# Turning Y and projecting it at other places of a self-attention turn, in a one-core decoder layer

## What was changed

TensorE's `turn_y` moves from the end of slot 1 to slot 2, behind the score matmuls and ahead of `sum_keys`, where `project` stood. `project` moves behind slot 2's `sum_keys`. ScalarE's copy of the turned rows moves from the head of slot 2 to behind its squares. In the expert stage a small copy of VectorE becomes a multiply and a maximum with the same result.

```diff
@@ TensorE, a_slot
                 if j == 2 and there(2):
-                    project(u - 2)
+                    turn_y(u - 2)
                 if j == 3 and there(0):
...
                     turn_x(u + 1)
                 if there(-((j - 3) // TB)):
                     sum_keys(u, j)
-                if j == 1 and there(2):
-                    turn_y(u - 2)
+                if j == 2 and there(2):
+                    project(u - 2)
@@ ScalarE, a_slot
                 k = TB * u + j
-                if j == 2 and there(2):
-                    copy_yT(u - 2)
                 if there(-((j - 2) // TB)):
                     exponentials(u, j)
...
                     act.activation(pair_sq[:, j % 2, 1024:SQ], PS[:].rearrange("p a b -> p (a b)")[:, 1024:SQ], ACT.Square
                                    ).then_inc(pair_ready, 1)
+                if j == 2 and there(2):
+                    copy_yT(u - 2)
                 if j == 3 and there(0):
                     copy_xT(u + 1, 1 - parity)
@@ VectorE, keep_ids of the expert stage
-                step(dve.tensor_copy(w_rows[:, j % KD, :], xu[j % XD][:, :, D + 1]))
+                weights = xu[j % XD][:, :, D + 1]
+                step(dve.scalar_tensor_tensor(w_rows[:, j % KD, :], weights, 1.0, weights, ALU.mult, ALU.max))
```

## What the kernel has to compute

```python
q, k, v = (bitlinear(x, w).reshape(B, S, 16, 8) for w in (wq, wk, wv))
scores = jnp.einsum('bshd,bstd->bsht', q, k) / 8 ** 0.5
attn = jax.nn.softmax(scores, axis=-1)
ctx = jnp.einsum('bsht,bstd->bshd', attn, v)
ctx = jnp.swapaxes(ctx, 1, 2).reshape(B, S, D)     # Y in the kernel
x = _layernorm(x + bitlinear(ctx, wo))
...
x = _layernorm(x + cross_attention(ctx_1024, x))
x = _layernorm(x + mixture_of_8_experts_top_2(x))
```

## The kernel as it stood

| | |
|---|---|
| time, median of 3 runs | 773.68 us (771.25 to 774.13) |
| profiled execution, its own time | 774.11 us |
| its span | 772.4 us |
| TensorE matmul busy | 617.1 us (80%) |
| TensorE weight load busy | 529.9 us (69%) |
| VectorE busy | 563.4 us (73%) |
| GpSimd busy | 480.0 us (62%) |
| ScalarE busy | 471.6 us (61%) |
| chain that ended last, share of the `sum_keys` matmuls | 10% |
| one turn of the self-attention loop (windows of the trace) | 22.7 to 23.0 us |
| of it TensorE matmul and VectorE busy, mean of 94.4 to 208.7 us | 21.1 us, 21.4 us |

### Its profile

How to read it: one execution, slowest core, us unless ns; L and a number is a source line. 1 busy time by engine, 2 the same in 40 slices (tenths; PEclk the granted TensorE clock), 3 DMA queues, 4 the chain that set the end, 5 groups by cost and what they waited for, 6 DMA issues and landing times.

```text
span 772.4 us, 19357 instructions
## 1 busy us (share of the span) xinstructions
PE 617.1 (80%) x6308; PEld 529.9 (69%) x6308; DVE 563.4 (73%) x1708; ACT 471.6 (61%) x966; POOL 480.0 (62%) x655
## 2 busy tenths in 40 slices
PE   1578999999897779999999999987876898977500
PEld 0367787787896668888888878876754677766500
DVE  3988999999965676778878787865556354478765
ACT  4665888888845467777676767754232344445524
POOL 6267777778862655546777776835447445566653
PEclk9999999999999599999999999999978799999855
DMA  6511121211224333433110000002111222442141
GB/s 182 187 15 21 22 25 24 24 20 24 38 79 151 123 138 140 183 137 133 34 34 17 30 18 25 17 24 70 53 59 57 81 71 66 121 134 65 42 129 54
DMA packets 113106, 55.39 MB, mean 72 GB/s; under 512 B 70624, under 2 KB 103840, under 8 KB 113024
## 3 DMA queue, kind: packets, MB, share of 16 engines
q1 hardware_dynamic: 103984, 25.46, 14.6%
q10 hardware_dynamic: 4496, 19.02, 6.3%
q0 software_dynamic: 4544, 9.84, 3.8%
HBM read 21.25 MB, written 33.05 MB: 70 GB/s over the span
## 4 chain that ended last, share of the span: by engine, by line
PE 51%; DVE 18%; issue 12%; ACT 9%; another core or an unknown queue 3%; POOL 3%; DMA 2%; SPq 1%; ACTq 0%; DVEq 0%; POOLq 0%
PE PS L1191 14%; PE PS L988 10%; PE PS L1099 5%; PE PS L1109 4%; DVE PS L1890 3%; DVE W_raw L2265 2%; PE PS L1299 2%; PE PS L1158 2%; DMA W_raw<-in_L_ffn_W_dram 2%; DVE bn L1843 1%; PE PS L1297 1%; PE PS L1282 1%; PE PS L1157 1%; ACT W_raw L1550 1%
## 5 line engine op out<-in xcount | busy, mean ns | idle before, releaser
L988 PE MATMUL PS<-prod,ident 128*128 128x144 f32 x1024 | 137.7, 294 | 8.8 <-DVE hctx L1870 8.5
L988 PEld LDWEIGHTS PS<-prod,ident 128*128 128x128 f32 x1024 | 132.0, 196 | 16.6 <-issue 9.4
L759 POOL TENSOR_TENSOR prod<-prod,v 128x2048 f32<-128x2048 f32 x32 | 117.5, 3673 | 33.2 <-ACT prod L1394 33.2
L1191 PE MATMUL PS<-W_raw 128*72 128x128 f32 x1024 | 131.0, 284 | 8.9 <-issue 4.9
L1191 PEld LDWEIGHTS PS<-W_raw 128*72 128x72 f32 x1024 | 117.2, 149 | 13.9 <-issue 7.5
L879 POOL DMA_INDIRECT ys<-W_raw,ids x78 | 77.5, 993 | 68.3 <-ACT W_raw L1626 40.8
L2153 DVE TENSOR_REDUCE m<-PS 128x8 f32<-128x1024 f32 x64 | 77.9, 1217 | 43.7 <-PE PS L1109 43.7
L2265 DVE SCALAR_TENSOR_TENSOR W_raw<-PS,W_raw 128x512 f16<-128x512 f32 x78 | 51.0, 685 | 63.8 <-ACT W_raw L1616 37.1
L819 POOL DMA_INDIRECT xs<-Y,spot_u x64 | 64.3, 1004 | 25.9 <-issue 15.0
L1890 DVE TENSOR_REDUCE PS<-pair_sq 128x128 f32<-128x1024 f32 x64 | 75.0, 1218 | 0.0
L1550 ACT ACTIVATE W_raw<-PS 128x1024 f32<-128x1024 f32 x64 | 65.8, 1028 | 14.8 <-remote 11.3
(11 more groups left out here) (320 smaller groups left out, 1552.6 us busy)
## 6 DMA issues: line engine op xcount, KB each, us to landing
xs<-pad ACTq DMA_DIRECT2D x16, 1152.0 KB, 4.6
Y<-xs SPq DMA_DIRECT2D x39, 144.0 KB
W_raw<-ys SPq DMA_DIRECT2D x16, 256.0 KB
W_raw<-in_L_ffn_W_dram SPq DMA_DIRECT2D x1, 2048.0 KB
shuffle<-hctx SPq DMA_DIRECT2D x32, 64.0 KB, 3.0
Y<-shuffle SPq DMA_DIRECT2D x32, 64.0 KB, 1.8
cs<-in_ctx_dram SPq DMA_DIRECT2D x8, 256.0 KB
out_dram<-W_raw SPq DMA_DIRECT2D x8, 256.0 KB, 2.3
```

Source lines behind the costliest of these rows:

```text
L759: pool.tensor_tensor(rows[:, :, 0:D].rearrange("p t (d h) -> p t d h", d=HD), a.broadcast_to((P, H, HD, H)), v.broadcast_to((P, H, HD, H)) ...
L988: last = pe.matmul(PS[:, 6, 0:TC], ident[:], prod2[:, i % 2, TC * t:TC * (t + 1)], start=(t == 0), stop=(t == H - 1))
L1191: last = pe.matmul(PS[0:HO, 7, a * P:(a + 1) * P], v_frame[:, i % 2, a, HO * n:HO * (n + 1)], PT[:, i % 2, 8 * a + n, :], start=(n == 0), ...
```

## On the chip

Change in run time: +2.3%.

| | before | after |
|---|---|---|
| time, median of 10 runs | 774.44 us (771.25 to 776.78) | 792.44 us (788.58 to 795.49) |
| ratio after to before | | 1.0228, 95% interval 1.0199 to 1.0257 |
| profiled execution, its own time | 774.11 us | 792.03 us |
| its span | 772.4 us | 790.3 us |

A forecast was written before the change was run, and what follows sets the result against it. In the steady self-attention turns TensorE and VectorE were taken as nearly tied. Six turns of 2.3 us, the 0.35 us won already counted, add 14 us, less a little for a later stage: 787.0 us, range 782.5 to 790.0.

The forecast's parts named there:

- the wait for the rounded Y: End of slot 1: TensorE's 1.58 us idle gets covered in slot 2, but GpSimd's product leaves about 0.35 us a turn.
- the add then waits: Slot 2: VectorE's residual add waits from 132.74 to about 135.1 for the projection, moving slot 3 by 2.3 to 2.4 us.
- the sum: Whole loop: six turns of 2.3 us make 14 us, with a little taken off for a later stage.
- a later stage may absorb a little of the wait: Behind the loop: a later stage may absorb some of the 14 us; a little was taken off, no size given.
- the expert stage's changed copy: Expert stage: the copy costs 0.16 us in 39 places with VectorE waiting around it, so changing it brings nothing.

The follow-up runs named there:

- the add that didn't wait: The kernel after, but in the loop's turns VectorE's residual add reads the rounded Y from SBUF instead of the projection: 779.64 us, ratio to before 1.0089.

## Review

### Why the prediction was too low

The main cause of the 18.0 us is the late projection. VectorE's residual add comes right behind slot 2's scores in VectorE's order; the projection that it reads now stands behind TensorE's 4.2 us of sums, so VectorE stands still 2.3 to 2.4 us in each of the six turns, 14.1 us in all, where it waited for nothing. The rest is TensorE's clock, which falls behind the idle time that this wait causes: 8.3 us in the traced execution, where a later stage took 3.9 us less. Moving the projection alone made the kernel before slower by 2.6% (793.07 us); with the projection and ScalarE's copy of the turned rows put back in the kernel after, it took 772.32 us, the time of before.

- That the wait for the rounded Y could be covered, but that GpSimd's product lets only 0.35 us of a turn be won: right in what is won. The wait fell from 1.58 to 0.60 us, and slot 2's sums came 0.33 us earlier, after waiting 0.70 us for that product.
- That the add then waits from the end of its scores to the end of the projection, and that slot 3 moves by 2.3 us in each of six turns, about 14 us, with nothing to give it back within the turn: right in mechanism and size. With TensorE kept busy by six matmuls a turn, the loop was 13.74 us longer than before, 2.29 us a turn.
- **The step that failed is the sum, which stopped at that wait: it took the matmuls behind a new idle time at their old length.** TensorE stands idle 1.73 us ahead of slot 3's sums, and in five of six turns of the profiled execution these took 5.83 us in place of 4.16, at a granted clock of 0.71 instead of 1.00. That is 5 x 1.67 = 8.3 us, and 13.7 + 8.3 is the loop's excess of 22.07 us. With the idle time filled by useless matmuls all six took 4.16 us and the kernel 786.74 us, 5.7 less than after the change. The price could have been read from the kernel before: ahead of the loop the same 32 instructions took 5.86 us behind 2.56 us of idle time.
- That a later stage may absorb a little of the wait: nothing shows it. With the wait alone, TensorE's idle time being filled, the start of the cross-attention took 55.6 us as before, and all behind it 473.10 us against 473.06. After the change that start did take 3.9 us less, 51.6 us in place of 55.6, at a higher granted clock (0.95 against 0.88 in its longer piece). It was as short (51.1 us) with the projection alone moved, the other kernel in which the clock fell under slot 3's sums, and took 55.6 to 55.7 us in the traces of all four kernels in which it didn't. Whether the one follows from the other is open; no run was made for it.
- That the expert stage's changed copy is worth nothing: right. It takes 151 ns where it took 158, and all that follows the cross-attention's start took 473.13 us against 473.06.

So 13.7 of wait and 8.3 of clock less 3.9 given back make 18.1 us by the windows, against 17.9 us between the spans; the part ahead of the loop was 0.3 us shorter. The forecast of 787.0 us is close to what the wait alone costs (786.74 us with the clock kept up), though partly by luck: the little that it took off for a later stage was not given back there. Its range ended below the measured 792.44 us because no term for the clock stood in it.

### What to carry to other kernels

When a producer moves behind a long piece of work on its engine, look at the order of its consumer's engine: what stands behind the consumer pays, here 2.3 us a turn, although the producer's engine does the same work. When a change puts a wait on TensorE, look in the trace of the kernel before for the same matmuls behind a wait of that kind and add their extra time, with the number of turns that may pay it as the width of the range.

### What the runs showed of the hardware

- TensorE's granted clock fell behind idle times of 1.72 to 1.73 us (with 0.39 us more shortly before), and not each time: the 32 matmuls behind them took 5.83 us in place of 4.16 in five of six turns after the change and in three of six with the projection alone moved. With most of the idle time filled by matmuls they took 4.16 us in all six. Shorter idle times left the sums behind them at 4.1 to 4.2 us in all six turns: 1.43 to 1.58 us at the end of slot 1 in the kernel before, and 1.1 us ahead of slot 3's sums with the add that didn't wait. With the projection alone moved, executions of the one program lay between 785.15 and 795.82 us; how much of that spread is the number of turns with the lower clock isn't shown, as only one of them was traced.
- A VectorE operation that reads two tensors from SBUF, issued while a GpSimd product ran, ended 0.15 us behind that product and took up to 1.67 us in place of 0.34, where the same operation with one of them in PSUM took 0.34 us while the same product ran.
